# Two graph layers with the degree folded into a diagonal matrix product, and own and neighbour products in one accumulation

## The chip, the core and the metric

The kernel runs on one NeuronCore of a Trainium2 chip. The core has five engines that each work through their own instructions in order and meet only at semaphores: PE (TensorE, the matrix array), DVE (VectorE), ACT (ScalarE), POOL (GpSimd) and SP (SyncE, which here only issues DMAs). PE keeps two rows in the profile, one for the matmuls and one, PEld, for the loads of the stationary operand, which overlap. Matmul results go to PSUM banks of 512 f32 per partition; DVE and ACT read them there, POOL works on SBUF alone. The metric is the time of one execution on the device, in microseconds (us).

## What is computed

x is 16 x 512 x 256 (batch, nodes, features), adj is one 512 x 512 matrix of zeros and ones for all batches. Four layers follow each other, each with a residual and a layer norm:

```
x = layernorm(x + attention(x, adj))          # layer 0: 8 heads, masked softmax
x = layernorm(x + mean_layer(x, adj, W1, b1)) # layer 1 here, "layer two" in the change's words
x = layernorm(x + gat(x, adj, W2, a_src, a_dst))
x = layernorm(x + mean_layer(x, adj, W3, b3)) # layer 3 here, "layer four"

mean_layer:  Wi, Wj = W[:, :256], W[:, 256:]
             mi = x @ Wi.T ;  mj = x @ Wj.T
             deg = adj.sum(axis=1)
             out = deg[:, None] * (mi + b) + adj @ mj
```

## The kernel before

A batch of x lies in SBUF as four tiles of 128 nodes by 256 features. The kernel is a software pipeline written out by hand: a step of 64 slots is run for j = 0 to 18, and in step j each engine does, slot by slot, the pieces that the table `WHEN` gives it. A number in that table below 64 belongs to batch j, one from 64 to 127 to batch j - 1, from 128 to 191 to batch j - 2, from 192 on to batch j - 3. So in the middle of the run four batches are in work at once: q and k of one, the 32 attention units of the next (one unit on every even slot: scores on PE, masked maximum on DVE in L671, exp on ACT in L468, transposes on PE in L932, copy out on ACT in L477, product with v in L947), layer 1 of the one before, and the graph attention and layer 3 of the oldest. Since each engine takes its pieces strictly in this order, a piece whose operand is late stops everything behind it on that engine. The score product of unit u also waits until DVE has read unit u - 2 (two banks `s_ps`).

Everything that is not attention proper (the "side" products) shares three PSUM banks `side_ps` in turn; `SIDE_ORDER` sorts the side products of a step by slot, and within one slot puts the larger number (the older batch) first. The n-th of them uses bank n mod 3 and waits, through `bank_free`, for the reader of the product three places ahead. There are 38 side products in a step.

f32 accuracy comes from f16 pairs: a tensor is split into a high part (ACT copies it to f16) and a low part (the rest, also f16), and a product takes three matmuls, high x high, low x high, high x low (`split_pairs`, `product`, L956).

Layers 1 and 3 (L is 1 or 3; `res[L]` is x in f32, scaled by 16) work so:

- `ln_apply` (DVE, L726) writes the normalised x to `res[L]`. `x_high` (ACT, L514) and `split_x` (POOL, L418) split it into `x1_h`, `x1_l` (or `x3_h`, `x3_l`).
- `transpose_x` (PE, L1013; pieces t1, t3) transposes `res[L]` in f32, four 128 x 128 transposes per half. It waits for `ln_apply` alone. `xT_high` (ACT, L525) and `xT_low` (DVE, L731) split the result into `x1T`, `x3T`.
- `aggregate` (PE; pieces ax1, ax3) multiplies the split x by the transposed adjacency, eight matmuls of 512 columns per half. It waits for both parts of x. `ax_high` (ACT, L519) and `ax_low` (DVE, L736) split the result into `ax`.
- `own_term` (pieces mi1, mi3) multiplies `x1T` or `x3T` by Wi, `neighbour_term` (mj1, mj3) multiplies `ax` by Wj: two pieces each, of 12 matmuls of 256 columns.
- `add_mi` (DVE, L744) adds the own product times the degree to `res[L]`, tile by tile; `add_mj` (DVE, L753) adds the neighbour product, two tiles at once. `add_bias` (POOL, L413) has added degree times bias before; it waits until x is split and transposed, as it overwrites `res[L]`.

The places of these pieces in a step, as slots modulo 64: t3 at 36 and 42; ax3, mi3 and mj3 all at 42, followed there by both t1; ax1 at 44 and 49; mi1 at 49 and 52; mj1 at 53 and 57. On POOL `split_x` of layer 3 stands at 32 and that of layer 1 at 37, on ACT `x_high` at 34 and 40. At slot 36 PE does the first t3 and after it one of the q products (six matmuls of 512 columns), at slot 38 the spread of the softmax sums (L998).

Of the kernel before, what the change touches and what calls it, by code (L numbers as in the profile page):

```python
# [27 lines left out]
P = 128  # L28
# [32 lines left out]
    "tensor": {"scores": [64 + u for u in UNIT], "transpose_p": [72 + u for u in UNIT],  # L61
# [18 lines left out]
def build(nc, x, xT, adj, adjT, wts, w_gat, a_src, a_dst, b_col_in, b_out, b_layer, out):  # L80
# [14 lines left out]
    with ExitStack() as ctx:  # L95
# [16 lines left out]
        deg_s = sb("deg_s", [P, NT], F32)  # L112
# [42 lines left out]
        zs = sb("zs", [P, 2, N], F32)  # L155
# [61 lines left out]
        mi_done, mi_ready, mj_done, mj_ready = two("mi_done"), two("mi_ready"), two("mj_done"), two("mj_ready")  # L217
# [35 lines left out]
        for L in (1, 3):  # L253
            bank_read[f"ax{L}"] = (ax_lo[L], 2, lambda k: k + 1)
            bank_read[f"mi{L}"] = (mi_ready[L], NT, lambda k: 2 * k + 2)
            bank_read[f"mj{L}"] = (mj_ready[L], 2, lambda k: k + 1)
# [3 lines left out]
        xT_used = {1: mi_done[1], 2: wh_done, 3: mi_done[3]}  # L260
# [110 lines left out]
        def _(pool):  # L371
# [43 lines left out]
            def split_x(b, L):  # L415
                pool.wait_ge(x_hi[L], count(1, b + 1))
                pool.wait_ge(ax_done[L], count(NC, b))
                pool.tensor_tensor(l_[L][:], res[L][:], h_[L][:], ALU.subtract).then_inc(x_lo[L], 1)  # L418
# [40 lines left out]
        def _(act):  # L459
# [51 lines left out]
            def x_high(b, L):  # L511
                act.wait_ge(ln_ready[L - 1], count(NT, b + 1))
                act.wait_ge(ax_done[L], count(NC, b))
# [647 lines left out]
```

## Time and profile before

| what | value |
|---|---|
| time, median of 3 runs | 1320.28 us (1318.32 to 1322.86) |
| span of the profiled execution, first to last instruction | 1321.0 us |
| PE matmul busy | 1213.4 us, 92% |
| DVE busy | 1120.8 us, 85% |
| ACT busy | 955.2 us, 72% |
| POOL busy | 402.3 us, 30% |

The profiled execution has no time of its own beside its span; the span lies inside the spread of the timed runs, 0.7 us above their median. The busy shares are those of the whole span, with its thin first and last steps. A step in the middle can be cut out of the trace, as every batch's load of x is issued at the same slot. A matmul's duration in the profile includes its way through the array, so matmuls overlap there: how much PE time one takes is read from the distance between starts. The granted clock of PE is printed with each stretch (1.00 is 2.4 GHz, 0.50 is 1.2 GHz).

### The profile page before, as it was taken

Reading aid. Unit: us, or ns where it says so; the run is one execution under the profiler, and the core shown is the slowest. Engines: PE = TensorE matmul, PEld = TensorE weight load, DVE = VectorE, ACT = ScalarE, POOL = GpSimd, SP = SyncE. Lnnn points to the kernel's source line nnn. Section 1 sums busy time; section 2 is a strip of 40 time slices with the busy share of each in tenths; the row PEclk is TensorE's granted clock in tenths of the full one; section 3 lists DMA queues with packets and bytes.
Section 4 is the critical chain, followed back from the end, with each engine's and each line's share of the span. In section 5 each row is a group of like instructions: output and inputs, shape, how many; then the busy total and the mean of one; then the engine's idle time right before and its main releaser. Section 6 shows DMA issues by size and latency. Waiting matters only on the chain. (4 is left out here: it accounts for less than half of the span.)

```text
span 1321.0 us, 32358 instructions
## 1 busy us (share of the span) xinstructions
PE 1213.4 (92%) x10208; PEld 876.6 (66%) x10208; DVE 1120.8 (85%) x2914; ACT 955.2 (72%) x2132; POOL 402.3 (30%) x327
## 2 busy tenths in 40 slices
PE   3878999999999999999999999999999999999765
PEld 1555767767676777767677676767667676767543
DVE  3866989989888998988899898989889898989774
ACT  3887877868686886878688786968878696876221
POOL 2214143240514324151432415142242515122212
PEclk9888999999999999999999999999999999999877
DMA  7111111011111100111110011111101111100000
GB/s 223 45 57 57 25 42 49 20 31 56 40 56 40 54 20 22 56 40 56 40 56 24 24 48 40 56 40 56 39 25 31 40 56 40 40 18 17 1 17 16
DMA packets 56656, 56.34 MB, mean 43 GB/s; under 512 B 7328, under 2 KB 51488, under 8 KB 56608
## 3 DMA queue, kind: packets, MB, share of 16 engines
q1 hardware_dynamic: 56608, 55.74, 14.9%
q8 instruction: 26, 0.43, 0.1%
q14 instruction: 22, 0.18, 0.0%
HBM read 22.15 MB, written 8.39 MB: 23 GB/s over the span
## 5 line engine op out<-in xcount | busy, mean ns | idle before, releaser
L477 ACT ACTIVATE pT<-pt_ps 128x512 f32<-128x512 f32 x512 | 304.7, 595 | 117.3 <-PE pt_ps L932 113.8
L468 ACT ACTIVATE p<-z,nmax 128x512 f32<-128x512 f32 x512 | 369.2, 721 | 10.6 <-DVE nmax L671 9.0
L671 DVE CUSTOM_DVE_ANT_0 z<-s_ps,mask 128x512 f32<-128x512 f32 x512 | 342.1, 681 | 14.3 <-issue 9.2
L932 PE MATMUL pt_ps<-ident,p 128*128 128x128 f32 x2048 | 312.4, 275 | 2.2 <-ACT pT L477 2.1
L932 PEld LDWEIGHTS pt_ps<-ident,p 128*128 128x128 f32 x2048 | 257.7, 143 | 54.6 <-issue 5.6
L925 PE MATMUL s_ps<-qkp 96*128 96x512 f16 x512 | 198.1, 387 | 25.7 <-DVE nmax L671 23.8
L947 PE MATMUL o_ps<-pT,v 128*32 128x256 f32 x2048 | 134.6, 386 | 2.8 <-ACT pT L477 2.8
L426 POOL TENSOR_SCALAR ve<-mv 128x4 f32<-128x4 f32 x64 | 12.4, 193 | 339.3 <-DVE mv L721 339.2
L726 DVE TENSOR_SCALAR res<-res,mv,rstd 128x256 f32<-128x256 f32 x256 | 102.2, 461 | 13.4 <-POOL rstd L430 12.0
L387 POOL TENSOR_TENSOR xt_l<-xt,xt_h 128x1024 f16<-128x1024 f32 x16 | 34.3, 2141 | 244.2 <-ACT xt_h L483 244.2
L405 POOL TENSOR_TENSOR qk<-qk 128x512 f16<-128x512 f32 x64 | 74.9, 1171 | 109.2 <-ACT qk L490 109.2
L468 ACT ACTIVATION_READ_ACCUMULATOR p<-z,nmax 128x1 f32 x512 | 101.4, 198 | 0.0
L714 DVE BATCH_NORM_STATS2 stats<-res 128x6 f32<-128x256 f32 x256 | 96.4, 418 | 4.4
L925 PEld LDWEIGHTS s_ps<-qkp 96*128 96x128 f16 x512 | 50.0, 98 | 72.9 <-DVE nmax L671 44.6
L413 POOL TENSOR_TENSOR res<-res,deg_b 128x1024 f32<-128x1024 f32 x32 | 75.4, 2355 | 56.7 <-PE side_ps L1013 39.3
L956 PE MATMUL side_ps<-wh,eT 128*128 128x256 f16 x768 | 91.6, 278 | 0.0
L956 PE MATMUL side_ps<-w_hi,ax 128*128 128x256 f16 x512 | 86.4, 273 | 0.0
L947 PEld LDWEIGHTS o_ps<-pT,v 128*32 128x32 f32 x2048 | 55.2, 109 | 46.7 <-issue 18.7
L956 PEld LDWEIGHTS side_ps<-wh,eT 128*128 128x128 f16 x768 | 76.7, 100 | 9.8
L418 POOL TENSOR_TENSOR x_l<-res,x_h 128x1024 f16<-128x1024 f32 x32 | 68.1, 2129 | 33.6 <-ACT x_h L514 31.0
L514 ACT ACTIVATE x_h<-res 128x1024 f16<-128x1024 f32 x32 | 33.9, 1059 | 57.4 <-DVE res L726 57.4
L525 ACT ACTIVATE x1T<-side_ps 128x512 f16<-128x512 f32 x32 | 17.4, 595 | 80.2 <-PE side_ps L1013 80.2
(123 smaller groups left out, 2596.8 us busy)
## 6 DMA issues: line engine op xcount, KB each, us to landing
qkp<-qk SPq DMA_DIRECT2D x384, 64.0 KB, 2.0
xt<-xT SPq DMA_DIRECT2D x16, 512.0 KB, 4.2
xr<-x SPq DMA_DIRECT2D x16, 512.0 KB, 3.3
out<-res SPq DMA_DIRECT2D x16, 512.0 KB, 3.2
zm<-adj SPq DMA_DIRECT2D x1, 1024.0 KB, 8.8
eT<-adjT SPq DMA_DIRECT2D x1, 1024.0 KB, 10.9
pT<-wq SPq DMA_DIRECT2D x1, 256.0 KB, 2.8
pT<-wk SPq DMA_DIRECT2D x1, 256.0 KB, 3.0
```

The source lines that it names most:

```text
L405: pool.tensor_tensor(qk16[:, c, LOW[w], :], qk[:, n % 2, :], qk16[:, c, HIGH[w], :], ALU.subtract).then_inc(qk_lo, 1)
L413: pool.tensor_tensor(res[L][:], res[L][:], deg_b[L][:], ALU.add).then_inc(bias_added[L], 1)
L418: pool.tensor_tensor(l_[L][:], res[L][:], h_[L][:], ALU.subtract).then_inc(x_lo[L], 1)
L468: act.activation(p[:, u % RING, :], z[:, u % RING, :], ACT.Exp, bias=nmax[:, u:u + 1], scale=-1.0, accum_out=sum_p[:, sum_column(u):sum_co ...
L477: act.activation(pT[:, grp % 2, g, :, P * (t % 2):P * (t % 2) + P], pt_ps[u % 2][:].rearrange("p (k q) -> p k q", k=NT), ACT.Copy).then_in ...
L671: dve.tensor_tensor_reduce(z[:, u % RING, :], s_ps[u % 2][:], mask[:, t, :], -SCORE, -FAR, ALU.add, ALU.min, nmax[:, u:u + 1]).then_inc(z_ ...
L714: dve.bn_stats(stats[:, L, t, :], src[:, t, :]).then_inc(st_ready[L], 1)
L726: dve.tensor_scalar(dst[:, t, :], src[:, t, :], mv[:, L, t, 0:1], rstd[:, L, t:t + 1], ALU.subtract, ALU.mult).then_inc(ln_ready[L], 1)
L925: pe.matmul(s_ps[u % 2][:], qkp[:, 0, h, P * t:P * t + P], qkp[:, 1, h, :], start=True, stop=True).then_inc(s_done, 1)
L932: mm = pe.transpose(pt_ps[u % 2][:, P * k:P * k + P], p[:, u % RING, P * k:P * k + P], ident[:])
L947: mm = pe.matmul(o_ps[DH * g:DH * g + DH, HALF * th:HALF * th + HALF], v[:, k, DH * h:DH * h + DH], pT[:, grp % 2, g, k, :], start=(k == 0 ...
L956: mm = pe.matmul(dst, lhs, rhs, start=(n == 0), stop=(n == len(pairs) - 1))
```

## The change

In layers 1 and 3 `transpose_x` is replaced by `scale_degree`: x is multiplied by a diagonal matrix of the degrees (`dg`, made once on DVE), from its f16 high and low parts, eight f16 matmuls of 128 columns per half in place of four f32 transposes. The result is x transposed and already times the degree. So own and neighbour products can be added up in PSUM: `layer_output` runs 24 matmuls per piece into one bank, and `add_m` on DVE adds a piece to `res[L]` once. `add_mi` and its degree column are gone. There are 34 side products in a step, and the banks rotate accordingly. The slots of all other pieces stay. `add_bias` no longer waits for the transposes. In the graph attention (layer 2) `logits` has one scratch row `zs` in place of two.

```diff
-               "apply0": [166, 166], "xT_low1": [170, 172], "ax_low1": [172, 177], "add_mi1": [177, 180],
-               "add_mj1": [180, 185], "mean_var1": [185], "apply1": [189, 189], "xT_low2": [192, 193],
+               "apply0": [166, 166], "xT_low1": [170, 172], "ax_low1": [172, 177], "add_m1": [180, 185], "mean_var1": [185], "apply1": [189, 189], "xT_low2": [192, 193],
                "neighbour_max": [201, 201, 201, 201], "logit_max": [201], "logits": [205, 205, 209, 209],
                "wh_low": [204, 206], "eT_low": [210, 210, 210, 215], "add_yo": [216, 219], "mean_var2": [220],
-               "apply2": [224, 224], "xT_low3": [229, 234], "ax_low3": [234, 234], "add_mi3": [234, 234],
-               "add_mj3": [234, 234], "mean_var3": [244], "apply3": [254, 254]},
+               "apply2": [224, 224], "xT_low3": [229, 234], "ax_low3": [234, 234], "add_m3": [234, 234], "mean_var3": [244], "apply3": [254, 254]},
     "tensor": {"scores": [64 + u for u in UNIT], "transpose_p": [72 + u for u in UNIT],
                "times_v": [88, 100, 105, 106, 125, 126, 145, 145], "q": [24, 36], "k": [28, 44], "v": [81, 82],
-               "r": [102, 142], "y0": [156, 161], "t1": [170, 170], "ax1": [172, 177], "mi1": [177, 180],
-               "mj1": [181, 185], "t2": [193, 193], "db": [196], "s": [202], "wh": [202, 204],
-               "ta": [210, 210, 212, 215], "yo": [215, 218], "t3": [228, 234], "ax3": [234, 234], "mi3": [234, 234],
-               "mj3": [234, 234]},
+               "r": [102, 142], "y0": [156, 161], "t1": [170, 170], "ax1": [172, 177], "m1": [181, 185], "t2": [193, 193], "db": [196], "s": [202], "wh": [202, 204],
+               "ta": [210, 210, 212, 215], "yo": [215, 218], "t3": [228, 234], "ax3": [234, 234], "m3": [234, 234]},
 }
-SIDE_STAGES = ["q", "k", "v", "r", "y0", "t1", "ax1", "mi1", "mj1", "t2", "db", "s", "wh", "ta", "yo", "t3", "ax3",
-               "mi3", "mj3"]
+SIDE_STAGES = ["q", "k", "v", "r", "y0", "t1", "ax1", "m1", "t2", "db", "s", "wh", "ta", "yo", "t3", "ax3",
```

The new and changed functions:

```diff
+                pool.wait_ge(x_hi[L], count(1, b + 1))
                 pool.wait_ge(x_lo[L], count(1, b + 1))
-                pool.wait_ge(xT_done[L], count(NC, b + 1))
                 pool.wait_ge(b_ready, 2)
                 pool.tensor_tensor(res[L][:], res[L][:], deg_b[L][:], ALU.add).then_inc(bias_added[L], 1)
...
+                    for t in range(NT):
+                        last = dve.tensor_scalar(dg[:, t, :], ident[:], deg[:, t:t + 1], None, ALU.mult)
+                    last.then_inc(setup_dve, 1)
...
             def xT_low(b, L, c):
                 dve.wait_ge(xT_hi[L], count(NC, b, c + 1))
-                dve.tensor_tensor(t_[L][:, 1, c, :], side_bank(f"t{L}", c)[:], t_[L][:, 0, c, :],
-                                  ALU.subtract).then_inc(xT_lo[L], 1)
+                if L == 2:
+                    dve.tensor_tensor(t_[L][:, 1, c, :], side_bank(f"t{L}", c)[:], t_[L][:, 0, c, :],
+                                      ALU.subtract).then_inc(xT_lo[L], 1)
+                else:
+                    dve.scalar_tensor_tensor(t_[L][:, 1, c, :], side_bank(f"t{L}", c)[:], AXS / XS,
+                                             t_[L][:, 0, c, :], ALU.mult, ALU.subtract).then_inc(xT_lo[L], 1)
 
             def ax_low(b, L, c):
                 dve.wait_ge(ax_hi[L], count(NC, b, c + 1))
                 dve.scalar_tensor_tensor(ax[L][:, 1, c, :], side_bank(f"ax{L}", c)[:], AXS / XS, ax[L][:, 0, c, :],
                                          ALU.mult, ALU.subtract).then_inc(ax_lo[L], 1)
 
-            def add_mi(b, L, i):
-
-                dve.wait_ge(mi_done[L], count(2, b, i + 1))
+            def add_m(b, L, i):
+
+                dve.wait_ge(m_done[L], count(2, b, i + 1))
                 dve.wait_ge(bias_added[L], count(1, b + 1))
-                for t in (2 * i, 2 * i + 1):
-                    dve.scalar_tensor_tensor(res[L][:, t, :], side_bank(f"mi{L}", i)[:, D * (t % 2):D * (t % 2) + D],
-                                             deg_s[:, t:t + 1], res[L][:, t, :],
-                                             ALU.mult, ALU.add).then_inc(mi_ready[L], 1)
-
-            def add_mj(b, L, i):
-
-                dve.wait_ge(mj_done[L], count(2, b, i + 1))
-                dve.wait_ge(mi_ready[L], count(NT, b, 2 * i + 2))
                 pair = res[L][:, 2 * i:2 * i + 2, :].rearrange("p t d -> p (t d)")
-                dve.scalar_tensor_tensor(pair, side_bank(f"mj{L}", i)[:], XS / (AXS * WS), pair,
-                                         ALU.mult, ALU.add).then_inc(mj_ready[L], 1)
-
...
-                dve.wait_ge(lz_ready, count(NT, b, t - 1))
-                dve.tensor_scalar(zs[:, t % 2, :], zm[:, t, :], scol[:, t:t + 1], SLOPE,
+                dve.wait_ge(lz_ready, count(NT, b, t))
+                dve.tensor_scalar(zs[:], zm[:, t, :], scol[:, t:t + 1], SLOPE,
                                   ALU.add, ALU.mult).then_inc(zs_ready, 1)
                 dve.wait_ge(zs_ready, count(NT, b, t + 1))
-                dve.scalar_tensor_tensor(zm[:, t, :], zm[:, t, :], scol[:, t:t + 1], zs[:, t % 2, :],
+                dve.scalar_tensor_tensor(zm[:, t, :], zm[:, t, :], scol[:, t:t + 1], zs[:],
                                          ALU.add, ALU.max).then_inc(lz_ready, 1)
...
+            def scale_degree(b, L, c):
+
+                pe.wait_ge(x_hi[L], count(1, b + 1))
+                pe.wait_ge(x_lo[L], count(1, b + 1))
                 pe.wait_ge(*bank_free(f"t{L}", c, b))
                 bank = side_bank(f"t{L}", c)
                 for t in range(NT):
-                    mm = pe.transpose(bank[:, P * t:P * t + P], res[L][:, t, P * c:P * c + P], ident[:])
+                    mm = product(bank[:, P * t:P * t + P], [(s[L][:, t, P * c:P * c + P], dg[:, t, :]) for s in (h_, l_)])
                 mm.then_inc(xT_done[L], 1)
...
-            def own_term(b, L, i):
-                pe.wait_ge(xT_lo[L], count(NC, b + 1))
-                pe.wait_ge(*bank_free(f"mi{L}", i, b))
-                bank = side_bank(f"mi{L}", i)
-                project(bank, f"{L}i", i, t_[L][:, 0], t_[L][:, 1]).then_inc(mi_done[L], 1)
-
-            def neighbour_term(b, L, i):
-                pe.wait_ge(ax_lo[L], count(NC, b + 1))
-                pe.wait_ge(*bank_free(f"mj{L}", i, b))
-                bank = side_bank(f"mj{L}", i)
-                project(bank, f"{L}j", i, ax[L][:, 0], ax[L][:, 1]).then_inc(mj_done[L], 1)
+            def layer_output(b, L, i):
+
+                if i == 0:
+                    pe.wait_ge(xT_lo[L], count(NC, b + 1))
+                    pe.wait_ge(ax_lo[L], count(NC, b + 1))
+                free, value = bank_free(f"m{L}", i, b)
+                if free not in (xT_lo[L], ax_lo[L]):
+                    pe.wait_ge(free, value)
+                bank = side_bank(f"m{L}", i)
+                for t in (2 * i, 2 * i + 1):
+                    o = slice(P * t, P * t + P)
+                    pairs = [q for w, y in (("i", t_[L]), ("j", ax[L])) for k in range(NC)
+                             for q in split_pairs(y[:, 0, k, o], y[:, 1, k, o],
+                                                  WH[f"{L}{w}"][:, k, :], WL[f"{L}{w}"][:, k, :])]
+                    mm = product(bank[:, D * (t % 2):D * (t % 2) + D], pairs)
+                mm.then_inc(m_done[L], 1)
```

PE around slot 36 of the looped step, before. `REGISTER_ALU` rows hold waits of the sequencer, `ln_ready2` is the normalised x of layer 3, `xt_lo` and `xt_hi` belong to the q product:

```order
L947 MATMUL o_ps<-pT,v 32x256 x8
L1010 REGISTER_ALU [waits ln_ready2]
L1013 MATMUL side_ps<-ident,res 128x128 [waits y0_ready]
L1013 MATMUL side_ps<-ident,res 128x128 x3
L982 REGISTER_ALU [waits xt_lo,xt_hi]
L956 MATMUL side_ps<-xt_h,w_hi 128x512 [waits qk_ready]
```

The same place in the changed kernel (`x_lo3`, `x_hi3` are the split parts of the same x; line numbers are the changed kernel's):

```order
L939 MATMUL o_ps<-pT,v 32x256 x8
L1012 REGISTER_ALU [waits x_lo3,x_hi3]
L948 MATMUL side_ps<-dg,x_h 128x128 [waits y0_ready]
L948 MATMUL side_ps<-dg,x_l 128x128
...
L948 MATMUL side_ps<-dg,x_l 128x128
L974 REGISTER_ALU [waits xt_lo,xt_hi]
L948 MATMUL side_ps<-xt_h,w_hi 128x512 [waits qk_ready]
```

The piece stands where it stood, ahead of the q product; the semaphores it waits for are later ones.

PE at slot 42, from the end of the aggregation to the transposes of layer 1, before. `xT_lo3` and `ax_lo3` say that the split of `x3T` and of `ax` is done:

```order
L956 MATMUL side_ps<-aT,x_l 128x512 x4
L956 MATMUL side_ps<-w_hi,x3T 128x256 [waits xT_lo3]
L956 MATMUL side_ps<-w_hi,x3T 128x256
L956 MATMUL side_ps<-w_lo,x3T 128x256
...
L956 MATMUL side_ps<-w_hi,x3T 128x256 [waits ax_lo3,xT_lo3]
...
L956 MATMUL side_ps<-w_hi,ax 128x256 [waits ax_lo3]
L956 MATMUL side_ps<-w_hi,ax 128x256
L956 MATMUL side_ps<-w_lo,ax 128x256
...
L956 MATMUL side_ps<-w_hi,ax 128x256 [waits mi_ready3,ax_lo3]
...
L1013 MATMUL side_ps<-ident,res 128x128 [waits mi_ready3,ln_ready0]
```

And in the changed kernel:

```order
L948 MATMUL side_ps<-aT,x_l 128x512 x4
L948 MATMUL side_ps<-w_hi,x3T 128x256 [waits ax_lo3,xT_lo3]
L948 MATMUL side_ps<-w_hi,x3T 128x256
L948 MATMUL side_ps<-w_lo,x3T 128x256
...
L948 MATMUL side_ps<-w_hi,ax 128x256 x2
L948 MATMUL side_ps<-w_lo,ax 128x256
...
L948 MATMUL side_ps<-dg,x_h 128x128 [waits ax_lo3,x_lo1,x_hi1]
```

The products with `x3T` stood between the aggregation and the products with `ax`; now the wait for both splits stands ahead of all of them.

DVE at slot 42, before:

```order
L731 TENSOR_TENSOR x3T<-side_ps,x3T 128x512
L736 SCALAR_TENSOR_TENSOR ax<-side_ps,ax 128x512 x2
L744 SCALAR_TENSOR_TENSOR res<-side_ps,deg_s,res 128x256 x4
L753 SCALAR_TENSOR_TENSOR res<-side_ps,res 128x512
L714 BN_STATS stats<-res 128x6 x2
L753 SCALAR_TENSOR_TENSOR res<-side_ps,res 128x512
L714 BN_STATS stats<-res 128x6 x2
L731 TENSOR_TENSOR x1T<-side_ps,x1T 128x512
```

And in the changed kernel:

```order
L736 SCALAR_TENSOR_TENSOR x3T<-side_ps,x3T 128x512
L741 SCALAR_TENSOR_TENSOR ax<-side_ps,ax 128x512 x2
L749 SCALAR_TENSOR_TENSOR res<-side_ps,res 128x512
L715 BN_STATS stats<-res 128x6 x2
L749 SCALAR_TENSOR_TENSOR res<-side_ps,res 128x512
L715 BN_STATS stats<-res 128x6 x2
L736 SCALAR_TENSOR_TENSOR x1T<-side_ps,x1T 128x512
```

Four additions of a tile are gone, the rest keeps its order.

## Rows read from the trace of the kernel before

**Rows 1.** Windows view of a step: us, busy PE, PEld, DVE, ACT, POOL, clock, DMA.

```profile
606.11:682.49 76.38, 73.83 (x640) 54.16 (x639) 68.52 (x182) 59.16 (x134) 24.91 (x20) 1.00 0.15 41
```

**Rows 2.** Timeline of SP: start, us, engine, line, operation; loads of x.

```profile
606.11 0.38 SPq L330 DMA_DIRECT2D xt<-xT  x1
...
682.50 0.38 SPq L330 DMA_DIRECT2D xt<-xT  x1
```

**Rows 3.** The waits view from 300 to 1064 us (ten rounds): us, times, longest.

```profile
PE side_ps L998 <- DVE rinv L687: 8.6, 10, 0.9
PE s_ps L925 <- DVE nmax L671: 8.4, 21, 0.5
...
PE side_ps L956 <- DVE x2T L731: 4.5, 10, 0.5
```

**Rows 4.** The timeline of PE: prices by the distance of starts.

```profile
610.24 0.19 PE L956 MATMUL side_ps<-wab_h,x2T 128*128 128x1 f16 x2
...
610.84 0.38 PE L956 MATMUL side_ps<-w_hi,x2T 128*128 128x256 f16 x2
...
631.05 2.78 PE L956 MATMUL side_ps<-wh,eT 128*128 128x256 f16 x24
...
659.12 1.04 PE L1013 MATMUL side_ps<-ident,res 128*128 128x128 f32 x8
```

**Rows 5.** The timeline, all engines, around slot 36.

```profile
639.57 2.23 DVE L726 TENSOR_SCALAR res<-res,mv,rstd 128x256 f32<-128x256 f32 x4
...
641.84 1.06 ACT L514 ACTIVATE x_h<-res 128x1024 f16<-128x1024 f32 x1 [0.56 <-DVE res L726]
...
641.97 0.66 PE L1013 MATMUL side_ps<-ident,res 128*128 128x128 f32 x4
...
643.06 2.13 POOL L418 TENSOR_TENSOR x_l<-res,x_h 128x1024 f16<-128x1024 f32 x1 [1.73 <-ACT x_h L514]
...
645.54 0.66 PE L998 MATMUL side_ps<-ident,rinv 128*128 128x128 f32 x4 [0.86 <-DVE rinv L687]
```

**Rows 6.** The timeline, all engines, slot 42.

```profile
652.75 1.03 PE L956 MATMUL side_ps<-aT,x_l 128*128 128x512 f16 x4
...
653.65 1.48 DVE L736 SCALAR_TENSOR_TENSOR ax<-side_ps,ax 128x512 f16<-128x512 f32 x2
653.82 0.60 ACT L519 ACTIVATE ax<-side_ps 128x512 f16<-128x512 f32 x1 [0.32 <-PE side_ps L956]
...
653.88 0.38 PE L956 MATMUL side_ps<-w_hi,x3T 128*128 128x256 f16 x2
```

**Rows 7.** The timeline, layer 1, slots 49 to 52.

```profile
665.85 1.03 PE L956 MATMUL side_ps<-aT,x_l 128*128 128x512 f16 x4
...
667.54 0.69 DVE L736 SCALAR_TENSOR_TENSOR ax<-side_ps,ax 128x512 f16<-128x512 f32 x1 [0.21 <-ACT ax L519]
```

**Rows 8.** The timeline and the windows view: PE after two idle stretches.

```profile
101.75 1.94 PE L947 MATMUL o_ps<-pT,v 128*32 128x256 f32 x16 [1.41 <-ACT pT L477]
...
124.80 1.11 PE L956 MATMUL side_ps<-aT,x_h 128*128 128x512 f16 x4 [2.13 <-issue]
...
101.70:105.10 3.40, 3.35 (x20) 1.18 (x21) 0.00 (x0) 2.49 (x6) 1.02 (x1) 0.50 0.00 0
125.60:129.00 3.40, 3.40 (x10) 1.22 (x8) 0.69 (x1) 1.30 (x3) 3.23 (x3) 0.50 0.52 184
```

**Rows 9.** The list of instruction groups by line: the additions that go.

```profile
L744 DVE SCALAR_TENSOR_TENSOR res<-side_ps,deg_s,res 128x256 f32<-128x256 f32 x128 | 56.0, 479 | 14.5 <-PE side_ps L956 14.4
```

**Rows 10.** The timeline of DVE: two of the logits.

```profile
462.90 0.75 DVE L791 SCALAR_TENSOR_TENSOR zm<-zm,scol,zs 128x512 f32<-128x512 f32 x1
463.57 0.48 DVE L788 TENSOR_SCALAR zs<-zm,scol 128x512 f32<-128x512 f32 x1
```

**Rows 11.** The timeline, the last batch's layer 3.

```profile
1298.09 1.12 PE L1013 MATMUL side_ps<-ident,res 128*128 128x128 f32 x4 [4.98 <-DVE res L726]
1299.20 2.12 POOL L418 TENSOR_TENSOR x_l<-res,x_h 128x1024 f16<-128x1024 f32 x1 [2.66 <-PE side_ps L1013]
```

More of the change, by code:

```diff
@@ L111, in build @@
         deg = sb("deg", [P, NT], F32)
-        deg_s = sb("deg_s", [P, NT], F32)
+        dg = sb("dg", [P, NT, P], F16)
         ident = sb("ident", [P, P], F32)
@@ L154, in build @@
         zm = sb("zm", [P, NT, N], F32)
-        zs = sb("zs", [P, 2, N], F32)
+        zs = sb("zs", [P, N], F32)
         dmax = sb("dmax", [P, NT], F32)
@@ L216, in build @@
         ax_done, ax_hi, ax_lo = two("ax_done"), two("ax_hi"), two("ax_lo")
-        mi_done, mi_ready, mj_done, mj_ready = two("mi_done"), two("mi_ready"), two("mj_done"), two("mj_ready")
+        m_done, m_ready = two("m_done"), two("m_ready")
         xT_done, xT_hi, xT_lo = ({L: sem(f"{name}{L}") for L in (1, 2, 3)} for name in ("xT_done", "xT_hi", "xT_lo"))
@@ L254, in build @@
             bank_read[f"ax{L}"] = (ax_lo[L], 2, lambda k: k + 1)
-            bank_read[f"mi{L}"] = (mi_ready[L], NT, lambda k: 2 * k + 2)
-            bank_read[f"mj{L}"] = (mj_ready[L], 2, lambda k: k + 1)
+            bank_read[f"m{L}"] = (m_ready[L], 2, lambda k: k + 1)
         for L in (1, 2, 3):
             bank_read[f"t{L}"] = (xT_lo[L], 2, lambda k: k + 1)
-        xT_used = {1: mi_done[1], 2: wh_done, 3: mi_done[3]}
+        xT_used = {1: m_done[1], 2: wh_done, 3: m_done[3]}
         def side_bank(name, part):
@@ L417, in split_x @@
                 pool.wait_ge(ax_done[L], count(NC, b))
+                pool.wait_ge(xT_done[L], count(NC, b))
                 pool.tensor_tensor(l_[L][:], res[L][:], h_[L][:], ALU.subtract).then_inc(x_lo[L], 1)
@@ L513, in x_high @@
                 act.wait_ge(ax_done[L], count(NC, b))
+                act.wait_ge(xT_done[L], count(NC, b))
                 act.activation(h_[L][:], res[L][:], ACT.Copy).then_inc(x_hi[L], 1)
@@ L517, in ax_high @@
                 act.wait_ge(ax_done[L], count(NC, b, c + 1))
-                act.wait_ge(mj_done[L], count(2, b))
+                act.wait_ge(m_done[L], count(2, b))
                 act.activation(ax[L][:, 0, c, :], side_bank(f"ax{L}", c)[:], ACT.Copy,
@@ L524, in xT_high @@
                 act.wait_ge(xT_used[L], count(2, b))
-                act.activation(t_[L][:, 0, c, :], side_bank(f"t{L}", c)[:], ACT.Copy).then_inc(xT_hi[L], 1)
+                act.activation(t_[L][:, 0, c, :], side_bank(f"t{L}", c)[:], ACT.Copy,
+                               scale=1.0 if L == 2 else AXS / XS).then_inc(xT_hi[L], 1)
             def wh_high(b, i):
@@ L841, in step @@
                         ax_low(b, 3, c)
-                    for i, b in due(j, slot, at["add_mi3"]):
-                        add_mi(b, 3, i)
-                    for i, b in due(j, slot, at["add_mj3"]):
-                        add_mj(b, 3, i)
-                        stats_mj(b, 3, i)
+                    for i, b in due(j, slot, at["add_m3"]):
+                        add_m(b, 3, i)
+                        stats_m(b, 3, i)
                     for _, b in due(j, slot, at["mean_var3"]):
@@ L878, in step @@
                         ax_low(b, 1, c)
-                    for i, b in due(j, slot, at["add_mi1"]):
-                        add_mi(b, 1, i)
-                    for i, b in due(j, slot, at["add_mj1"]):
-                        add_mj(b, 1, i)
-                        stats_mj(b, 1, i)
+                    for i, b in due(j, slot, at["add_m1"]):
+                        add_m(b, 1, i)
+                        stats_m(b, 1, i)
                     for _, b in due(j, slot, at["mean_var1"]):
@@ L1006, in output, with transpose_x @@
                 project(bank, "o", i, o_h, o_l).then_inc(y0_done, 1)
-            def transpose_x(b, L, c):
-                pe.wait_ge(ln_ready[L - 1], count(NT, b + 1))
+            def transpose_x(b, c):
+                pe.wait_ge(ln_ready[1], count(NT, b + 1))
+                pe.wait_ge(*bank_free("t2", c, b))
+                bank = side_bank("t2", c)
+                for t in range(NT):
+                    mm = pe.transpose(bank[:, P * t:P * t + P], res[2][:, t, P * c:P * c + P], ident[:])
+                mm.then_inc(xT_done[2], 1)
+            def scale_degree(b, L, c):
+                pe.wait_ge(x_hi[L], count(1, b + 1))
+                pe.wait_ge(x_lo[L], count(1, b + 1))
                 pe.wait_ge(*bank_free(f"t{L}", c, b))
@@ L1117, in step @@
                             gat_out(b, part, 2 * part + 1)
+                        elif name == "t2":
+                            transpose_x(b, part)
                         elif name[:-1] == "t":
-                            transpose_x(b, int(name[-1]), part)
+                            scale_degree(b, int(name[-1]), part)
                         elif name[:-1] == "ax":
                             aggregate(b, int(name[-1]), part)
-                        elif name[:-1] == "mi":
-                            own_term(b, int(name[-1]), part)
-                        elif name[:-1] == "mj":
-                            neighbour_term(b, int(name[-1]), part)
+                        elif name[:-1] == "m":
+                            layer_output(b, int(name[-1]), part)
             run_steps(pe, step)
```

11 lines of the change are left out of this document (7 added, 4 removed).

## The prediction

> **What bounds the kernel now.** I read first the windows view of one whole step, from one load of x to the next. Two loads lie 76.4 us apart [rows 2], and in that stretch PE is busy 73.8 us of 76.38, DVE 68.5, ACT 59.2, POOL 24.9, at a granted clock of 1.00 [rows 1]. PE sets the pace. Its busy time counts each matmul's way through the array, so I checked it by the distances of starts: 24 f16 matmuls of 256 columns take 2.78 us from the first start to the last end and two take 0.38, so one costs (2.78 - 0.38) / 22 = 0.109 us and the way through the array adds 0.38 - 0.109 = 0.27 to the last; eight f32 transposes of 128 columns start over 1.04 - 0.27 = 0.77 us, 0.11 each; 24 matmuls of one column lie between 610.24 and 610.84, 0.025 each [rows 4]. PE's work is thus a nearly closed stream, and what counts is how long it stands still. The waits view lists what stops it over ten steps: the softmax sums 8.6 us, the attention maxima 8.4 us, x2T 4.5 us [rows 3]: 0.9, 0.8 and 0.5 us per step. A wait that PE gains goes into the time in full, unless an old wait goes in its place; work that DVE loses is worth at most the waits of PE on DVE.
>
> **PE's arithmetic: nothing.** Per step, 16 transposes of 0.109 us go (1.75 us) and 32 f16 matmuls of 128 columns come. No row shows that shape; it lies between one column (0.025) and 256 columns (0.109) [rows 4], so between 0.8 and 3.5 us for the 32, -0.95 to +1.75 us net. The 256-column price is close to proportional to the columns, so I take half of it, 0.055 us, and a net of 0. The products with Wi and Wj stay 96 per step. (The Trainium skill, "TensorE: Matmul & The Clock Gate", section "Wait — 56ns, not 53.3ns?", gives 55.6 ns from start to start for 128 columns at full clock; by it the net is +0.03 us per step.)
>
> **DVE's arithmetic: nothing, by cover.** Eight additions of 0.479 us per step go [rows 9], about 3.5 us of DVE. They stand where DVE already waits for PE: 14.4 of the 14.5 us of idle before that line end with PE's products. DVE has 76.4 - 68.5 = 7.9 us of slack per step, and its work between slots 58 and 20, where PE waits for it, is untouched. The two `logits` that follow another one directly now wait for its end: 462.90 + 0.75 = 463.65 against a start at 463.57 [rows 10], some 0.1 us each; the first exp of the layer has none of it ahead and the second one, so I take +0.1 us per step on PE, which waits for these exps. The four multiplications that build the diagonal cost about 0.5 us once. The bias addition on POOL can start earlier and is behind nothing that PE waits for; if it meets DVE's in-SBUF work it may cost what such a meeting costs now, the normalisation at 2.23 us [rows 5]; I take 0 and keep 0.8 us per step for the upper end.
>
> **First new wait: t3 at slot 36.** Before, PE started these transposes at 641.97, right behind the normalisation, which ends at 639.57 + 2.23 = 641.80. Now they need both parts of x3: ACT's high part runs 641.84 to 642.90 and POOL's low part 643.06 to 645.19 [rows 5]. So PE stands from 641.97 to about 645.3, 3.3 us. Queued behind are six q matmuls (1.3 us), a score and its transposes (0.66 us) and the spread of the sums (L998). That last one stood for 0.86 us until 645.54 anyway [rows 5]. Now it starts at 645.3 + 0.44 + 1.3 + 0.66 = 647.7. Net: +2.15 us per step. DVE, which needs PE's scores, is pushed back with it and cannot help: its chain from the graph attention's output to the normalisation was continuous before.
>
> **Second new wait: the products at slot 42.** The last four aggregation matmuls start at 652.75 and are issued until 653.6; the own products followed at 653.88, and their 24 matmuls (2.6 us) hid the eviction of `ax`: ACT 653.82 to 654.42, DVE until 653.65 + 1.48 = 655.13 [rows 6]. Now the first of the 48 needs that `ax_lo3`, so it starts at 655.2 and not 653.88: +1.3 us per step. Layer 1 is milder: its last `ax_low` ends at 667.54 + 0.69 = 668.23, 1.5 us after its aggregation ends (665.85 + four matmuls of 512 columns at 2 x 0.109 = 666.7) [rows 7]; with the first own product gone from slot 49, only two units' scores and transposes (1.3 us) stand between, so +0.3 us. The product piece at slot 57 is twice as long as before, but PE has the same total work by then and DVE resumes 0.2 us after it as before.
>
> **The clock.** Over the step above the clock stays at 1.00 [rows 1], its longest stop being the 0.86 us of rows 5. Where PE stood longer it fell: after 2.13 us of idle ended at 124.80, the stretch 125.60 to 129.00 ran at 0.50, and after 1.41 us ended at 101.75 so did 101.70 to 105.10 [rows 8]. That is 1.2 GHz in place of 2.4, and PE loses half of 3.4 us, 1.7 us, when all of the slow stretch falls on work. A stop of 3.3 us in each step is longer than both. I expect a fall in nearly every step, partly spent in the stop itself: +1.3 us. (The Trainium skill, same page, section "HAM oscillation — how this bites in real kernels", says that idle gaps between bursts of matmuls put the clock back to half and each burst then begins cold. Rows 8 agree.) It speaks against this change, as the gap here comes once per batch.
>
> **The sum.** Per step 2.15 + 1.3 + 0.3 + 1.3 + 0.1 = 5.15 us. Layer 3 runs 16 times; 15 of these in steps with other batches: 77.3 us. The last batch is alone and its chain is bare: t3 started at 1298.09 and would start after 1299.20 + 2.12 = 1301.3 [rows 11], +3.3 us, and the eviction of `ax` adds the 1.6 us that the own products hid, +4.9 us. With 0.5 us for the setup: 1321.0 + 77.3 + 4.9 + 0.5 = 1403.7 us of span. The span stands 0.7 us above the median of the runs shown, so 1403 us.
>
> **The rivals.** (a) The same waits, but the clock holds at 1.00, as the slow stretch needs an idle one that falls well: 1403 - 15 x 1.3 = 1383 us. For it: the stop of 0.86 us passes in every step without a fall, and rows 8 are two cases only, both from the thin first steps. (b) The clock falls twice a step, after the stop at slot 42 also (1.6 us against the 1.41 us of rows 8), or POOL's earlier addition meets DVE: + 0.8 to 1.7 us per step, 1415 to 1428 us. (c) Faster: DVE, relieved by 3.5 us per step, comes early enough that PE's waits for the maxima and x2T (1.3 us per step [rows 3]) go, and x3 is split before PE arrives at slot 36; 1320 - 15 x 1.3 = 1300 us. It decides only if the split is done by 641.97, 3.2 us earlier than now; the chain to it (DVE, then ACT, then POOL) has no piece that the change shortens. (d) No change: PE's new waits fall into time that it has anyway, 1320 us. It has 76.4 - 73.8 = 2.5 us of idle per step, too little for 4.6 us, so this needs a mistake in my reading of the waits; the order of PE's instructions shows the wait for the split directly ahead of the piece. That the change would not do what it says is excluded by the same order.
>
> **How the numbers follow.** Forecast 1403 us, chance 0.6, its own range 1390 to 1413 (clock between 0.6 and 1.7 us per step). Rival (a) 0.2, rival (b) 0.1, mixtures between (a) and no change, such as a second wait that hides, 0.03; (c) 0.03, (d) 0.04. The unknown price of the 128-column matmul moves every case by -15 to +27 us at its ends, but near the middle by a few us. The range takes in (a) with some room and most of (b): 1375 to 1424 us. A measurement of this kernel can tell about 0.3% from no change. Faster by over that 0.03, within it 0.04, slower 0.93.
>
> **What would show it.** In the profile after: PE idle of about 3.3 us ahead of the first t3 of each step, ended by POOL's x_l; idle of about 1.5 us ahead of the 48 products of layer 3, ended by DVE's `ax`; the wait for the softmax sums gone; stretches at 0.50 once per step just behind slot 36; loads of x 81 to 82 us apart. If the loads are 80 us apart and the clock is 1.00 throughout, (a) holds. If 128-column matmuls start 0.08 us or more apart, my zero for PE's arithmetic was wrong. If the idle ahead of t3 is under 1 us, the main step has failed.

## The result, and the profile after

The changed kernel takes 1455.6 us (median of four runs, 1454.7 to 1456.3), the kernel before 1319.7 us (1318.3 to 1322.9): a ratio of 1.103, 95% interval 1.100 to 1.106. The forecast was 1403 us with a range of 1375 to 1424. The sign was right and the two large waits that were foreseen are there, but 53 us are missing, some 4.3 us in each looped step. They come from a wait that the forecast put at nothing.

From the page of the kernel after: the span, the engines' busy time, and the two DMA queues that fetch instructions.

```profile
span 1453.0 us, 32598 instructions
...
PE 1253.1 (86%) x10464; PEld 900.2 (62%) x10464; DVE 1066.9 (73%) x2789; ACT 957.3 (66%) x2132; POOL 400.8 (28%) x327
...
q14 instruction: 76, 0.62, 0.1%
q8 instruction: 27, 0.44, 0.1%
```

The waits view of the kernel after from 300 to 1064 us, against [rows 3] (nine rounds here, ten there):

```profile
PE side_ps L948 <- POOL x_l L414: 31.0, 9, 3.5
PE side_ps L948 <- DVE x2T L733: 18.8, 9, 2.2
PE side_ps L948 <- DVE ax L741: 15.0, 17, 1.5
DVE x2T L733 <- issue: 14.0, 9, 1.7
...
PE s_ps L917 <- DVE nmax L672: 11.3, 18, 1.2
...
DVE z L672 <- issue: 5.3, 13, 0.6
```

The first line is the forecast stop ahead of t3, and the wait for the softmax sums, [rows 3] first line, has left the list. The third line holds both waits for `ax`. The second line is what was not foreseen: x2T stood in [rows 3] with 4.5 us in ten rounds and has 18.8 us in nine. The fourth says where it comes from: DVE itself stands still ahead of the piece that makes x2T, and waits for nothing that the profile shows ("issue").

Timeline of the kernel after, SP: two loads of x.

```profile
740.33 0.38 SPq L325 DMA_DIRECT2D xt<-xT  x1
...
826.01 0.38 SPq L325 DMA_DIRECT2D xt<-xT  x1
```

The same timeline, PE and DVE just behind the point where the loop jumps back:

```profile
739.44 0.69 DVE L672 CUSTOM_DVE_ANT_0 z<-s_ps,mask 128x512 f32<-128x512 f32 x1 [0.29 <-issue]
740.06 0.08 DVE L672 DVE_READ_ACCUMULATOR2_ANT nmax<- 128x1 f32 x1
...
740.19 0.39 PE L917 MATMUL s_ps<-qkp 96*128 96x512 f16 x1 [0.87 <-DVE nmax L672]
...
741.82 1.29 DVE L733 TENSOR_TENSOR x2T<-side_ps,x2T 128x512 f16<-128x512 f32 x2 [1.68 <-issue]
...
743.24 0.60 PE L948 MATMUL side_ps<-x2T,wab_h 128*128 128x512 f16 x1 [2.22 <-DVE x2T L733]
```

The loads are 85.7 us apart, against 76.4 in [rows 2]; over four rounds the mean is 86.27, as every third round takes 87.8 us, with longer stretches at the low clock. DVE ends its maximum at 740.06 + 0.08 = 740.14 and starts the next piece at 741.82. PE waits 2.22 us for it.

The windows view of the kernel after: the whole round, a stretch around the end of this stop, and the stretch behind the stop ahead of t3.

```profile
740.60:826.29 85.69, 76.52 (x656) 55.18 (x655) 65.00 (x172) 59.21 (x134) 24.91 (x20) 0.96 0.13 37
742.70:745.90 3.20, 2.66 (x7) 0.99 (x8) 2.22 (x7) 0.81 (x2) 0.00 (x0) 0.50 0.71 224
783.40:786.80 3.40, 3.38 (x15) 1.73 (x16) 1.66 (x8) 1.30 (x3) 1.20 (x2) 0.51 0.43 106
```

Against [rows 1] PE is busy for 2.7 us more with nearly the same work (the clock was at 1.2 GHz for part of it), DVE for 3.5 us less, as forecast, and 9.2 us of PE's round are idle instead of 2.5. The clock falls twice in the round: behind t3, where it was forecast, and behind the stop for x2T.

The places that the forecast named, timeline of the kernel after:

```profile
779.78 1.06 ACT L511 ACTIVATE x_h<-res 128x1024 f16<-128x1024 f32 x1 [0.56 <-DVE res L727]
...
781.06 2.12 POOL L414 TENSOR_TENSOR x_l<-res,x_h 128x1024 f16<-128x1024 f32 x1 [1.79 <-ACT x_h L511]
...
783.42 0.26 PE L948 MATMUL side_ps<-dg,x_h 128*128 128x128 f16 x1 [3.45 <-POOL x_l L414]
...
791.45 0.23 PE L948 MATMUL side_ps<-dg,x_h 128*128 128x128 f16 x1
...
791.91 1.03 PE L948 MATMUL side_ps<-aT,x_h 128*128 128x512 f16 x4
...
796.19 0.69 DVE L741 SCALAR_TENSOR_TENSOR ax<-side_ps,ax 128x512 f16<-128x512 f32 x1 [1.03 <-ACT ax L516]
...
797.03 0.38 PE L948 MATMUL side_ps<-w_hi,x3T 128*128 128x256 f16 x2 [1.50 <-DVE ax L741]
...
811.55 0.38 PE L948 MATMUL side_ps<-w_hi,x1T 128*128 128x256 f16 x2 [0.19 <-DVE ax L741]
```

The stop at t3 is 3.45 us, the one for `ax` 1.50, and the eight products with the diagonal at full clock take 0.46 us from 791.45 to 791.91, 0.057 each.

### The profile page after: what moved, and what is told of

Its sections match the earlier page's. It is cut to its first block and busy times, and to the rows that moved or that the text cites. A ratio compares the mean times of both kernels' runs of the same rounds, so it can differ in the third digit from the quotient of the medians.

```text
span 1453.0 us, 32598 instructions
## 1 busy us (share of the span) xinstructions
PE 1253.1 (86%) x10464; PEld 900.2 (62%) x10464; DVE 1066.9 (73%) x2789; ACT 957.3 (66%) x2132; POOL 400.8 (28%) x327
## 5 line engine op out<-in xcount | busy, mean ns | idle before, releaser
L924 PE MATMUL pt_ps<-ident,p 128*128 128x128 f32 x2048 | 320.7, 280 | 2.5 <-ACT pT L473 2.5
L924 PEld LDWEIGHTS pt_ps<-ident,p 128*128 128x128 f32 x2048 | 267.1, 147 | 66.7 <-issue 16.1
L917 PE MATMUL s_ps<-qkp 96*128 96x512 f16 x512 | 205.3, 402 | 29.4 <-DVE nmax L672 24.4
L749 DVE SCALAR_TENSOR_TENSOR res<-side_ps,res 128x512 f32<-128x512 f32 x64 | 44.2, 691 | 110.3 <-PE side_ps L948 110.3
L948 PE MATMUL side_ps<-dg,x_h 128*128 128x128 f16 x256 | 39.4, 240 | 68.1 <-POOL x_l L414 50.9
L948 PE MATMUL side_ps<-w_hi,ax 128*128 128x256 f16 x512 | 90.8, 273 | 0.0
L741 DVE SCALAR_TENSOR_TENSOR ax<-side_ps,ax 128x512 f16<-128x512 f32 x64 | 44.2, 691 | 56.4 <-ACT ax L516 56.4
```

The lines of the kernel that those rows point to most:

```text
L741: dve.scalar_tensor_tensor(ax[L][:, 1, c, :], side_bank(f"ax{L}", c)[:], AXS / XS, ax[L][:, 0, c, :], ALU.mult, ALU.subtract).then_inc(ax_ ...
L749: dve.scalar_tensor_tensor(pair, side_bank(f"m{L}", i)[:], XS / (AXS * WS), pair, ALU.mult, ALU.add).then_inc(m_ready[L], 1)
L917: pe.matmul(s_ps[u % 2][:], qkp[:, 0, h, P * t:P * t + P], qkp[:, 1, h, :], start=True, stop=True).then_inc(s_done, 1)
L924: mm = pe.transpose(pt_ps[u % 2][:, P * k:P * k + P], p[:, u % RING, P * k:P * k + P], ident[:])
L948: mm = pe.matmul(dst, lhs, rhs, start=(n == 0), stop=(n == len(pairs) - 1))
```

## The experiments

A round here is the distance of two loads of x, a mean over four rounds in the middle of the run. For the missing 4.3 us a round my theory (F) was instruction fetch: DVE's loop body has come to lie 14 instructions earlier in its code (563 executed instructions ahead of the looped step instead of 577) and is fetched anew in every round. The instruction queue moved 76 packets of 8 KB instead of 22, and in the looped part (300 to 1064 us) 44 instead of none; q8 moved none there in either kernel. The trace's records of single packets and register instructions, which no view prints, tie them to DVE: its branch back ends at 736.46, two of the packets start at 737.40 and 739.79, and DVE's next register instruction comes at 739.17, 2.8 us behind the branch. In the kernel before it comes 0.3 us behind. The rival was that the new waits themselves push DVE back and throw the clock twice. The later runs take the change's own waits one by one.

**e1_pad24.** 24 one-column memsets of an unused tile on DVE, ahead of the loop; each runs once.

```diff
                 if isinstance(j, int) and j == 1:
+                    for i in range(24):
+                        dve.memset(pad[:, i:i + 1], 0.0)
                     setup_wab_low()
```

> The changed kernel with 24 one-column writes more on DVE ahead of the looped step, which use no result and move where DVE's loop body lies in its code. Theory F (fetch): in the changed kernel the loop body of DVE begins a few instructions ahead of a code block's end, so it spans one block more and is fetched again in each of the 12 rounds; DVE stands on issue for 0.3 and 1.7 us after each jump back, x2T is late for PE, and the clock falls a second time. Then the instruction packets on q14 go back from 76 to 20 to 30, PE's wait for x2T goes from 2.2 to about 0.5 us, the rounds shorten from 86.3 to about 82 us, and the time is 1400 to 1420 us. Rival W (work): the late x2T comes from DVE's own order or from the clock; then 1455 to 1458 us and q14 stays at 76.

Measured: 1402.2 us, ratio 1.064 (1.057 to 1.070) to 1318.3 us beside it. From the page, the waits view from 300 to 1064 us, and two loads of x, in this kernel:

```profile
q14 instruction: 22, 0.18, 0.0%
...
PE side_ps L951 <- POOL x_l L415: 31.0, 9, 3.5
PE side_ps L951 <- DVE ax L742: 15.2, 18, 1.5
PE s_ps L920 <- DVE nmax L673: 8.0, 20, 0.5
PE side_ps L1077 <- DVE eT L800: 5.8, 10, 0.6
PE side_ps L951 <- DVE x2T L734: 4.5, 10, 0.5
...
634.55 0.38 SPq L326 DMA_DIRECT2D xt<-xT  x1
...
716.47 0.38 SPq L326 DMA_DIRECT2D xt<-xT  x1
```

Twenty-four instructions more make the kernel 53 us faster. The fetches are gone, DVE's register instruction follows the branch after 0.3 us, the wait for x2T is the 4.5 us of [rows 3] again, the clock falls only behind t3, and a round is 81.92 us long. The two foreseen waits stand unchanged. (F) holds, and what is left is the change itself.

**e2_before_pad114.** The kernel before with 114 such memsets, so that its loop begins where that of the changed kernel does inside a block of 128 instructions: 577 + 114 = 691 = 5 x 128 + 51, and 563 = 4 x 128 + 51.

> The kernel before with 114 one-column writes on DVE ahead of the looped step, and nothing else. They cost up to 7 us once. Theory F: DVE's loop body lies as in the changed kernel, 128 instructions on, so that q14 shows about 75 packets, DVE stands on issue behind each jump back and the 12 rounds are 2 to 5 us longer each: 1350 to 1380 us. Rival W: 1322 to 1328 us, 22 packets.

Measured: 1358.0 us in one run, against 1318.3. From its page and waits view (300 to 1064 us):

```profile
q14 instruction: 78, 0.64, 0.2%
...
PE side_ps L959 <- DVE x2T L732: 21.2, 10, 2.3
...
DVE x2T L732 <- issue: 15.8, 10, 1.8
```

The same fetches, the same standing DVE (2.8 to 3.1 us from the branch to the next register instruction) and the same wait for x2T, without any part of the change. Rounds in which the clock holds are 78.5 us long (+2.1), and those in which it falls behind the stop about 80; their mean over four is 79.32. So the fetch costs 2.1 us, and the clock that it throws 1.5 to 1.9 more where it falls.

**e3_before_wait_x.** The kernel before; the f32 transposes of layers 1 and 3 wait for the split of x as well, as in the changed kernel.

```diff
                 pe.wait_ge(ln_ready[L - 1], count(NT, b + 1))
+                if L != 2:
+                    pe.wait_ge(x_hi[L], count(1, b + 1))
+                    pe.wait_ge(x_lo[L], count(1, b + 1))
```

> The kernel before, with one wait more: PE's f32 transposes of layers 1 and 3 wait until x is split, as the changed kernel's do. Theory S (the stops): PE stands 3.3 us at slot 36 of each step, 2.2 us net, and the clock falls once behind it, 1.3 to 1.7 us: 3.5 to 3.9 us per step and 1375 to 1385 us. Rival: the scaled f16 products themselves, not the wait, are what costs there; then this stays at 1320 us.

Measured: 1373.4 us in one run, a round of 79.67 us, +3.3; the clock falls in two of three rounds. Its waits view, 300 to 1064 us:

```profile
PE side_ps L1016 <- POOL x_l L418: 33.9, 10, 3.4
PE s_ps L925 <- DVE nmax L671: 7.9, 20, 0.5
PE side_ps L956 <- DVE x2T L731: 4.5, 10, 0.5
```

The forecast had 2.15 + 1.3 = 3.45 for this wait and its clock. The wait alone, with old transposes and old additions, gives nearly that: the rounds take 78.3, 79.7 and 80.9 us in turn, so it costs 1.9 us where the clock holds, and 1.5 or 2.7 us more where the clock falls for a shorter or a longer stretch. The rival of the expectation is out.

**e4_before_wait_ax.** The kernel before; the first own product of layer 3 waits for both parts of `ax`.

```diff
                 pe.wait_ge(xT_lo[L], count(NC, b + 1))
+                if L == 3 and i == 0:
+                    pe.wait_ge(ax_lo[L], count(NC, b + 1))
                 pe.wait_ge(*bank_free(f"mi{L}", i, b))
```

> The kernel before, with one wait more: the first own product of layer 3 waits for both halves of ax_low, as the joint product of the changed kernel does. Theory S: +1.3 to 1.4 us per step, no fall of the clock, so 1340 to 1345 us. Rival C: a stop of 1.6 us is enough for a fall of the clock as well: 1360 to 1370 us.

Measured: 1337.9 us in one run, a round of 77.75 us, +1.37 (forecast 1.3), and no fall of the clock in the middle of the run, though PE stands 1.5 us (waits view, 300 to 1064 us):

```profile
PE side_ps L956 <- DVE ax L736: 14.6, 10, 1.5
```

So a stop of that length, between busy stretches, does not throw the clock here; in [rows 8] a slow stretch went with one of 1.41 us, among the thin first steps.

**e5_filler.** e1 with 12 matmuls of 512 columns, on data that has nothing to do with it, into t3's bank ahead of the wait for `x_lo`. It adds work whose result is overwritten. The wait for the bank moves ahead of it in all diagonal products.

```diff
+                pe.wait_ge(*bank_free(f"t{L}", c, b))
+                bank = side_bank(f"t{L}", c)
+                if L == 3 and c == 0:
+                    product(bank[:], [(WH["q"][:, 0, 0:P], aT[:, 0, :])] * 12)
                 pe.wait_ge(x_hi[L], count(1, b + 1))
                 pe.wait_ge(x_lo[L], count(1, b + 1))
-                pe.wait_ge(*bank_free(f"t{L}", c, b))
-                bank = side_bank(f"t{L}", c)
```

> The changed kernel with the 24 writes, and 12 matmuls of 512 columns more on PE in each step, right where it would stand ahead of the first t3 of layer 3; their result is overwritten. 12 x 0.216 = 2.6 us of a stop of 3.5 us, so they lie in idle time. Theory C (clock): the fall behind that stop costs 1.7 us per step; with PE at work it does not come, the granted clock is 1.00 in mid-run, and the time falls from 1402 by 12 to 14 x 1.7 us, to 1378 to 1383 us, with more work on PE. Rival N: the slower stretch hides beside other waits, 1400 to 1404 us.

Measured: 1387.3 us, ratio 1.049 (1.045 to 1.053), against 1402.2 for e1: 15 us faster with more to do. The round is 80.45 us, 1.47 less, and the clock does not fall. PE still waits for the same `x_lo`, but briefly, and the windows view has the stretch behind it at 1.00:

```profile
666.84 0.22 PE L951 MATMUL side_ps<-dg,x_h 128*128 128x128 f16 x1 [0.67 <-POOL x_l L415]
...
666.80:670.20 3.40, 3.36 (x27) 2.52 (x28) 2.87 (x12) 2.06 (x5) 1.20 (x2) 1.00 0.45 110
```

So the clock behind t3 costs 1.5 us a round (forecast 1.3). The time is 4 us above the expected range, which had 1.7 us for it, and above rival (a), 1383 us, whose case this run is but for the added work.

**e6_t3_later.** e1 with t3's first half at slot 40 instead of 36.

```diff
-    "xT_high3": [228, 234] ... "xT_low3": [229, 234] ... "t3": [228, 234]
+    "xT_high3": [232, 234] ... "xT_low3": [233, 234] ... "t3": [232, 234]
```

> The changed kernel with the 24 writes and the first t3 of layer 3 four slots later on PE, ACT and DVE (slots 40, 40 and 41 modulo 64), behind the q product and the spread of the sums. Theory S: the stop of 3.5 us and the fall behind it go, the 1.1 us wait for the softmax sums comes back: 81.9 - 3.5 - 1.7 + 1.2 = 77.9 us per round, 1344 to 1352 us. Rival L: the piece is now late for the aggregation and its banks, so that half or more of the stop moves to slot 42: above 1365 us.

Measured: 1368.8 us, ratio 1.035 (1.031 to 1.039), a round of 79.27 us. The stop and its clock are gone, but the round is 1.4 us longer than expected. The time is that of rival L, but not for its reason: the waits for `ax` at slot 42 stand unchanged. Waits view, 300 to 1064 us:

```profile
PE side_ps L951 <- DVE ax L742: 15.2, 18, 1.5
PE s_ps L920 <- DVE nmax L673: 12.1, 30, 0.5
PE side_ps L993 <- DVE rinv L689: 9.9, 10, 1.0
```

The wait for the sums is back with 1.0 us (0.9 before), and PE waits for the maxima in three places of a round, not two. Of 3.5 us of stop and 1.4 of clock, 4.9 in all, 2.65 came off the round. Of the rest, 1.3 us is what the wait for the sums had cost anyway; by the starts of PE's score products, 0.5 us more went to the maxima near slot 38 and 0.4 between there and slot 42.

**e7_m3_later** (e1, the joint products of layer 3 two and four slots later) and **e8_both_later** (e6 and e7 together).

```diff
-    "add_m3": [234, 234] ... "m3": [234, 234]
+    "add_m3": [238, 241] ... "m3": [237, 239]
```

> The changed kernel with the 24 writes and the two joint products of layer 3 moved from slot 42 to slots 45 and 47 on PE (their additions to 46 and 49 on DVE), behind the transposes and the first aggregation of layer 1. Theory S: the stop of 1.67 us for ax goes, the rest stays: 80.3 us per round, 1376 to 1382 us. Rival: DVE, which gets the additions later, becomes late for the score products, and nothing is won: 1400 us.

> Both moves with the 24 writes. Theory S: 77.9 - 1.7 = 76.2 us per round, that is the round of the kernel before (76.4), and 1320 to 1328 us in all: the moves give back all that the change cost, and DVE's 3.5 us less per round buy next to nothing, as PE is the bound. Rival D: DVE's relief counts once the stops are gone, and the time falls clearly below the kernel before: under 1312 us.

Measured: e7 1403.1 us (one run), e8 1400.6 us, ratio 1.059 (1.057 to 1.062). Both theories missed; e7 has the time of its rival, but PE's waits for the maxima are those of e1. e8 is 32 us slower than e6. The waits views, e7 first; from e8 also the timeline of POOL and PE at the new stop:

```profile
PE side_ps L951 <- POOL x_l L415: 31.0, 9, 3.5
PE side_ps L951 <- issue: 14.8, 9, 1.7
```

```profile
PE side_ps L951 <- issue: 22.4, 9, 2.5
PE side_ps L993 <- DVE rinv L689: 8.9, 9, 1.0
...
679.38 1.16 POOL L401 TENSOR_TENSOR qk<-qk 128x512 f16<-128x512 f32 x1 [3.59 <-ACT qk L487]
680.50 2.35 POOL L409 TENSOR_TENSOR res<-res,deg_b 128x1024 f32<-128x1024 f32 x1
682.80 2.13 POOL L415 TENSOR_TENSOR x_l<-res,x_h 128x1024 f16<-128x1024 f32 x1
...
685.03 0.22 PE L951 MATMUL side_ps<-dg,x_h 128*128 128x128 f16 x1 [2.49 <-issue]
```

With m3 out of slot 42, the next in the queue are the diagonal products of layer 1, and they now wait for the split of that layer's x. POOL works through a split of q and k and a bias addition first, and is late: it ends at 684.93, and PE starts at 685.03, so that the wait which the view calls "issue" is one for `x_l`. The 48 products of m3 had hidden that. The stop of 2.5 us in e8 throws the clock once a round, the stop of 1.7 in e7 does not add a fall.

**e9_joint_later.** e6, and m3 at slot 44, the second k product at 43, layer 1's pieces at slots 45, 46, 49, 54 and 57, POOL's `add_bias3` one slot later.

```diff
-    "m3": [234, 234] ... "k": [28, 44] ... "t1": [170, 170] ... "ax1": [172, 177] ... "m1": [181, 185] ... "add_bias3": [229]
+    "m3": [236, 236] ... "k": [28, 43] ... "t1": [173, 173] ... "ax1": [174, 177] ... "m1": [182, 185] ... "add_bias3": [230]
```

These are the entries of PE and POOL beside those of e6; the pieces of ACT and DVE that read these products move with them.

> The kernel of the later t3 (padded DVE code, first transposition of layer 3 at slot 40; round 79.27 us, 1368.8 us), and in addition: joint products of layer 3 at slot 44, key product of the second half one slot earlier (43), transposes of layer 1 at slot 45 and their products, reads and additions pushed behind them, POOL's bias addition of layer 3 one slot later. My theory: each stop is a product that stands too early for the chain that feeds it, so with three slots (some 3.6 us) more for x_lo of layer 1 and two (2.4 us) for ax_lo of layer 3 the stop of 1.67 us goes and none of 2.65 us comes in its place; what is left is the rinv wait of 1.15, 0.58 at the scores, 0.39, 0.35 and 0.6 at x2T: round 77.5 us (76.9 to 78.1), 1342 us. Rival: slots 42 to 57 are full, and what layer 3 gives back, layer 1 loses at m1 (slots 54, 57) and x2T: round 79 to 80 us, 1365 to 1380 us.

Measured: 1348.5 us, ratio 1.020 (1.018 to 1.023), a round of 78.14 us. Waits view, 300 to 1064 us:

```profile
PE s_ps L920 <- DVE nmax L673: 17.7, 37, 0.7
PE side_ps L993 <- DVE rinv L689: 9.9, 10, 1.0
```

Neither `x_l` nor `ax` stops PE any more, and the kernel is still 1.8 to 2.3% slower than before. What stops it are many short waits for the maxima (17.7 us against 8.4 in [rows 3]). The round, just above the expected range, is 1.1 us shorter than in e6, where the stop that went was 1.67.

**e10_joint_r_later** (e9) and **e11_before_r_later** (the kernel before), each with `"r": [103, 142]` in place of `[102, 142]`.

> The kernel of the run before it (joint products and layer 1 later), and the first transposition of rinv one slot later (39 instead of 38). My theory: the 1.15 us for which TensorE stands there for DVE's reciprocal go but for 0.1, and the normalising behind it on DVE comes up to 1.2 us later, for which nothing waits at once: round 1.0 us shorter than in the run before, about 76.5 us and 1326 us, level with the kernel before the change. Rival: the products with values at slots 41 and 42 then wait for the bank that the normalising has to read, and take the gain back: no difference within 0.3 us of round, 1342 us.

> The kernel before the change, with the first transposition of rinv one slot later (39 instead of 38) and nothing else. It tells how much of what the run before it wins has nothing to do with the change. My theory: its 0.86 us a round goes, round 75.5 to 75.7 us, 1308 us (1305 to 1312), so that the change at its best is about 1.3% slower than the kernel before at its best. Rival: the wait moves to the normalising or to the next product, 1318 to 1322 us, no difference.

Measured: 1348.6 and 1318.7 us, beside 1348.5 and 1322.1. Neither tests what it was meant to. The attention units stand on even slots, so 103 falls between the same two units as 102, and the two programs are the same, instruction for instruction, as those without the edit. They serve as repeats: two kernels with equal code differed by 0.0% and 0.3% (0.9973, interval 0.9953 to 0.9993). The second interval leaves out 1.000 although nothing differs, so a difference of 0.3% between kernels says nothing here. Whether the wait for the sums can be moved away stays open.

## Why the forecast missed, step by step

One round, by PE's distances from start to start beyond the usual ones, and the padded kernel of e1 as the change without its accident:

| term of the sum, us per round | forecast | measured |
| --- | --- | --- |
| stop ahead of t3, gross | 3.3 | 3.52 |
| less the wait for the sums, net | 2.15 | 2.2 |
| stop at slot 42 | 1.3 | 1.40 (0.27 before, 1.67 after) |
| stop at m1 | 0.3 | 0.35 |
| clock behind t3 | 1.3 | 1.4 in e1, 1.7 in the changed kernel |
| logits | 0.1 | 0.24 |
| PE's arithmetic | 0 | 0 (0.053 to 0.057 per matmul of 128 columns) |
| round of the change alone (e1) | 81.5 | 81.92 |
| DVE late behind the loop's jump: x2T 1.7, maximum 0.4 | 0 | 2.1 |
| clock behind that | 0 | 1.3, and more in every third round |
| round | 81.5 | 86.27 |

- **The waits** came where they were put, within 0.25 us each, and e3 and e4 show the two large ones alone as a cause. The one at m1 and that of the logits stand in the timeline only.
- **The clock behind t3** fell once per round, as forecast, and e5 shows that the idle stretch throws it.
- **DVE's removed additions** bought nothing that the rounds show: DVE is busy 3.5 us less in a round, and the measured terms add up to the round of e1 (76.38 + 2.2 + 1.4 + 0.35 + 1.4 + 0.24 = 81.97) with nothing left for a gain, or for a meeting of POOL's bias addition with DVE. No run takes the additions away alone.
- **The step that failed** is the sentence that DVE's work between slots 58 and 20, where PE waits for it, is untouched, together with rival (b), which allowed a second fall of the clock only behind slot 42. The instructions there are the same, but the place of the whole body in DVE's code is not. Before, the 8 KB blocks that held the body were fetched once: no fetch stands between 300 and 1064 us. After, five fetches fall in each round, and DVE stands 0.29 and 1.68 us on "issue" behind the jump. PE has no slack there, waits 0.87 and 2.22 us close together, and the clock falls again. e1 takes it away from the changed kernel and e2 puts it into the old one. It is worth 53 us of the 1455.6.
- **Luck.** That e1 takes 1402.2 us, beside a forecast of 1403, is in part luck. Its rounds are 0.4 us longer than forecast, 5 us over the twelve looped ones, and in the profiled executions what follows DVE's last branch grew by 12.0 us where the forecast had 3 x 5.15 + 4.9 = 20.4.

The Trainium skill, "Runtime: NRT & Kernel Launch", section "Instruction fetch mechanics", says that a taken branch whose target is not in the small instruction window forces a fetch before execution goes on. The runs agree, with 1.68 us of "issue" behind the jump. The section speaks of blocks of 16 KiB. The 27 packets of q8 (0.44 MB) have that size here, but the 76 of q14 (0.62 MB), on which the extra fetches stand, are 8 KB each, and for these the measurement decides.

That the body spans one block more in the bad position is an inference. e2 copies the position inside a block and gets the same fetches, but where a block begins was not seen. How many blocks the engine keeps was not measured, and only three positions were seen. Why the second fall of the clock comes in each round of the changed kernel and only in some of e2's, where the stop is as long, also stays open.

## What to carry to other kernels

For a looped kernel, count each engine's instructions ahead of the loop and in its body, before and after a change: here 14 instructions fewer ahead of the loop were enough for its body to be fetched again in every round. The signs are packets on the instruction queue in the middle of the run and "issue" idle right behind the loop's jump, and 24 harmless instructions ahead of the loop undid it here. Folding two products into one accumulation joins their waits as well: the early product no longer covers the eviction that the late one needs, and on a bound PE that cost more here than the additions it saved on an engine with slack. A piece that is moved later uncovers whatever stood behind it in the queue (e7, e8), so look at that piece's operand first.

## What the runs showed of the hardware

- 24 one-column memsets on DVE, run once, made the kernel 53 us faster; 114 of them made the kernel before 40 us slower (one run).
- Stops of 3.4 to 3.5 us ahead of t3 were followed by a stretch at 1.2 GHz in every round of e1 and in two of three rounds of e3. The 1.5 us stops of e4 were not. Stops of 2.5 us were, in every round (e8). Stops of 2.3 us were followed by one in some rounds (e2).
- Twelve more matmuls of 512 columns in a gap made the round 1.5 us shorter (e5), as they kept the clock at 2.4 GHz.
